# One-hot MLP on eight cores: the first group of indices as a broadcast load in place of a cast and a spread on TensorE

## The chip, the cores and the metric

The kernel runs on all eight cores of one Trainium2 chip, in two dies of four. Every core does the same work on its own 512 of 4096 samples and holds all weights; the cores exchange nothing. The metric is the device time of the slowest core in microseconds.

## What is computed

Each sample is 48 category numbers of 0 to 47. They are one-hot coded and go through an MLP with batch norm:

```
oh = one_hot(z, 48).reshape(4096, 48 * 48)
x = relu(bn1(oh @ w1.T + b1))            # 2304 -> 512
x = relu(bn2(x @ w2.T + b2))             # 512 -> 256
for i in range(2):
    h = relu(bn(x @ rw1[i].T + rb1[i]))  # 256 -> 256
    x = relu(bn(h @ rw2[i].T + rb2[i]) + x)
y = x @ wout.T + bout
```

## The kernel before

Activations are kept with features on the 128 partitions and the core's 512 samples along the free axis. The 2304 rows of w1 are cut into 18 chunks of 128. A chunk takes 16 positions of z (a *group*; there are three) and 8 categories: partition p of the one-hot chunk is 1 where z at position p mod 16 equals the category that belongs to p. Six chunks share a group and differ only in their categories, which stand in `cats`.

The first layer (`fc1_product`, line 223) is done in float32r with w1 split in two: `w1_hi`, a rounded copy that ScalarE makes (lines 360 and 364), and `w1_lo`, the rest, which VectorE makes by a subtraction that waits for `w1_hi` (line 435). For each chunk TensorE multiplies `w1_hi` and `w1_lo` into four accumulators of 128 features, 8 products of 512 columns, 144 in all. Chunks 0 to 2 are handled in halves of 256 features (`HALVED`), so that TensorE can start on the first half. VectorE makes the one-hot chunks (line 427) in nine slots.

All loads are issued by SP, in the order in which they stand in its program, on one queue: first the indices `z_rows`, then w1 in nine loads (`W1_LOADS`: 1, 1, 1, 1, 2, 3, 3, 3, 3 chunks, each chunk 256 KB), with the indices of group 1 and 2 (`z_wide`) behind loads 4 and 6, and last the vectors and the weights of the later layers. `z_wide` is a broadcast load: 16 rows of z are read eight times, so that they fill 128 partitions.

Group 0 comes another way. `z_rows` is loaded as it is, 16 rows; VectorE casts it to bf16 in two halves (line 479, `z_exact`); TensorE multiplies it by the 0/1 matrix `pick` (lines 299 and 302), which puts the 16 rows on 128 partitions of PSUM; VectorE compares these with the categories (lines 413 and 416). `pick` is made from an iota of GpSimd, and the unused rows of `z_exact` are cleared by GpSimd. Ahead of the spread TensorE runs five matmuls of 512 columns on constants (`WARM_UP`, line 296), and behind it five of 256 (`fill`, line 228); their results are not used.

After the first layer the dense layers follow in two halves of the samples, with batch norm on ScalarE and the residual sums on VectorE, and y is stored.

Of the kernel before, what the change touches and what calls it, by code (L numbers as in the profile page):

```python
# [5 lines left out]
ALU = mybir.AluOpType  # L6
# [3 lines left out]
I32 = mybir.dt.int32  # L10
BF16 = mybir.dt.bfloat16

P = 128
# [6 lines left out]
TB = B // CORES  # L20
# [28 lines left out]

WARM_UP = 5  # L50
FILL = TB // 2
assert sum(W1_LOADS) == CHUNKS and M1 == 2 * M2 and P == NG * CG
# [27 lines left out]
def mlp_kernel(nc, z_t, w1_t, dense_t, bn_vectors, wout_t, bout, y):  # L80
    with ExitStack() as ctx:
# [43 lines left out]

        z_in = sem("z_in")
        z_cleared = sem("z_cleared")
        z_exact_ready = sem("z_exact_ready")
        pick_index_set = sem("pick_index_set")
        pick_ready = sem("pick_ready")  # L130
        z_spread = sem("z_spread")
        z_wide_in = [sem(f"z_wide_in{g}") for g in range(1, GROUPS)]
        w1_in = [sem(f"w1_in{i}") for i in range(len(W1_LOADS))]
        vectors_in = sem("vectors_in")
# [39 lines left out]

        z_ps = even_ps[0]

        block = ctx.enter_context(nc.Block())

        @block.sync
        def _(sp):  # L180
            def load_w1(i):
                chunks = slice(W1_FIRST[i], W1_FIRST[i] + W1_LOADS[i])
                rows = slice(W1_FIRST[i] * P, (W1_FIRST[i] + W1_LOADS[i]) * P)
                sp.dma_start(w1_raw[:, chunks, :],  # L184
                             w1_t[rows, :].rearrange("(p c) h -> p c h", c=W1_LOADS[i])
                             ).then_inc(w1_in[i], 16)

            def load_z_wide(g):
                sp.dma_start(z_wide[:, g - 1, :], z_t[g * NG:(g + 1) * NG, :].partition_broadcast(CG)
                             ).then_inc(z_wide_in[g - 1], 16)  # L190
# [12 lines left out]
            early = slice(0, half + quarter)  # L203
            sp.dma_start(y[:, early], y_row[:, early]).then_inc(y_stored, 16)

            sp.wait_ge(y_stored, 16 * 2)

        @block.gpsimd
        def _(pool):

            nc.gpsimd.iota(cat_index[:, :], [[P, CGROUPS]], base=0,
                           channel_multiplier=1).then_inc(cat_index_set, 1)

            nc.gpsimd.iota(pick_index[:, :, :], [[0, CG], [1, NG]], base=0,
                           channel_multiplier=-1).then_inc(pick_index_set, 1)

            nc.gpsimd.memset(z_exact[:, :], 0.0).then_inc(z_cleared, 1)

        @block.tensor
        def _(pe):  # L220
# [4 lines left out]

            def fill(count):
                for _ in range(count):
                    nc.tensor.matmul(fc1_ps[M1 - 1][:, :FILL], one_w, one_rows[:, :FILL],
                                     start=True, stop=True)

            def fc1_halved_chunk(k):
                pe.wait_ge(onehot_ready, k + 2)
                for h, blocks in enumerate((range(0, M2), range(M2, M1))):

                    pe.wait_ge(w1_hi_ready, 2 * k + h + 1)
                    for m in blocks:
                        fc1_product(m, k, w1_hi, k == 0, False)
                    pe.wait_ge(w1_lo_ready, 2 * k + h + 1)
                    for m in blocks:
                        last = fc1_product(m, k, w1_lo, False, False)  # L240
                last.then_inc(onehot_used, 1)

            def fc1_chunk(k):

                pe.wait_ge(onehot_ready, k + 2)
                pe.wait_ge(w1_hi_ready, pieces_through(k))
                for m in range(M1):
                    fc1_product(m, k, w1_hi, False, False)

                pe.wait_ge(w1_lo_ready, pieces_through(k))  # L250
                for m in range(M1):
                    last = fc1_product(m, k, w1_lo, False, False)
                last.then_inc(onehot_used, 1)

            def fc1_last_chunks():

                pe.wait_ge(onehot_ready, CHUNKS + 1)
                pe.wait_ge(w1_hi_ready, pieces_through(CHUNKS - 1))
# [89 lines left out]
        def _(act):  # L348
# [8 lines left out]
            for k in range(HALVED):  # L357
                act.wait_ge(w1_in[LOAD_OF_CHUNK[k]], 16)
                for cols in HALVES:
                    nc.scalar.activation(w1_hi[:, k, cols], w1_raw[:, k, cols],  # L360
                                         ACT.Copy).then_inc(w1_hi_ready, 1)
            for k in range(HALVED, CHUNKS):
                act.wait_ge(w1_in[LOAD_OF_CHUNK[k]], 16)
                nc.scalar.activation(w1_hi[:, k, :], w1_raw[:, k, :],  # L364
# [45 lines left out]
        def _(dve):  # L410
            def make_first_onehot():
                dve.wait_ge(z_spread, 1)
                nc.vector.tensor_scalar(onehot[:, 0, :half], odd_ps[1][:, :half], cats[:, 0:1],
                                        None, ALU.is_equal).then_inc(onehot_ready, 1)
                dve.wait_ge(z_spread, 2)
                nc.vector.tensor_scalar(onehot[:, 0, half:], z_ps[:, half:], cats[:, 0:1],
                                        None, ALU.is_equal).then_inc(onehot_ready, 1)

            def make_onehot(k):
                g, cg = divmod(k, CGROUPS)  # L420
                if cg == 0:
                    dve.wait_ge(z_wide_in[g - 1], 16)
# [16 lines left out]
            def fold_batch_norm():  # L439
# [3 lines left out]
                def done(ins):  # L443
# [28 lines left out]

            dve.wait_ge(pick_index_set, 1)
            nc.vector.tensor_scalar(pick[:, :, :], pick_index[:, :, :], 0, None,
                                    ALU.is_equal).then_inc(pick_ready, 1)
            dve.wait_ge(z_in, 16)
            dve.wait_ge(z_cleared, 1)
            for cols in (slice(0, half), slice(half, TB)):
                nc.vector.tensor_copy(z_exact[:NG, cols], z_rows[:, cols]).then_inc(z_exact_ready, 1)
            dve.wait_ge(cat_step, 2)  # L480
            make_first_onehot()
            for k in range(HALVED):
                if k > 0:
                    make_onehot(k)
                for h, cols in enumerate(HALVES):
                    split_lo(k, cols, w1_in[LOAD_OF_CHUNK[k]], 2 * k + h + 1)
            for k in range(HALVED, CHUNKS):
                make_onehot(k)
                split_lo(k, slice(0, HD1), w1_in[LOAD_OF_CHUNK[k]], pieces_through(k))
            fold_batch_norm()  # L490
# [70 lines left out]
```

## Time and profile before

| | |
|---|---|
| median of 3 runs | 64.89 us (64.88 to 65.72) |
| the profiled execution, its own time | 64.61 us |
| its span, slowest core (core 2) | 62.8 us |
| spans of the eight cores | 61.7 to 62.8 us |
| TensorE busy | 59.9 us, 95% of the span |
| VectorE, ScalarE, GpSimd busy | 28.3, 26.1 and 1.0 us |
| DMA | 6.93 MB, mean 110 GB/s |

The span is the time from the first to the last instruction of a core; the device time has some 1.8 us more around it. Times in rows are microseconds from the start of the span. TensorE's busy time counts matmuls by modelled ends and these overlap, so the start-to-start time of products says more than their length. The rows come from the slowest core unless they say otherwise.

### The profile page before, as it was taken

The numbers are of one execution on the slowest core, as the hardware profiler recorded it, in microseconds if no ns is written. First come the engines' busy times: TensorE is split into PE (matmuls) and PEld (weight loads), VectorE is DVE, ScalarE is ACT, GpSimd is POOL, SyncE is SP. The second block draws the span as 40 slices with busy tenths as digits, with TensorE's granted clock in tenths as the row PEclk, the third lists the DMA queues.
The fourth block names the chain that finished last, engine by engine and source line by source line (L and its number), as shares of the span: only waits on it lengthen the run. The fifth ranks groups of instructions, "written<-read, shape, count | busy, mean of one in ns | idle before, by whom it ended". The sixth has DMA issues, their size and how long they took to land.

```text
span 62.8 us, 769 instructions; the slowest of 8 cores (61.7 to 62.8 us)
## 1 busy us (share of the span) xinstructions
PE 59.9 (95%) x276; PEld 48.0 (76%) x276; DVE 28.3 (45%) x68; ACT 26.1 (42%) x51; POOL 1.0 (2%) x7
## 2 busy tenths in 40 slices
PE   5999989999999999999999999999999999999970
PEld 1348857878888888888888888888888888889940
DVE  3459719579999899977000000000000055003880
ACT  5435044257580686010000456223056644852970
POOL 6000000000000000000000000000000000000000
PEclk9999999999999999999999999999999999999999
DMA  0399899999999995200000000000000000000000
GB/s 0 138 232 137 256 344 240 284 387 331 258 254 373 412 369 250 123 0 10 0 0 0 0 0 0 0 0 0 0 0 10 0 0 0 0 0 0 0 0 1
DMA packets 2041, 6.93 MB, mean 110 GB/s; under 512 B 484, under 2 KB 486, under 8 KB 1910
## 3 DMA queue, kind: packets, MB, share of 16 engines
q1 hardware_dynamic: 2036, 6.89, 36.0%
q8 instruction: 2, 0.03, 0.2%
q14 instruction: 1, 0.01, 0.0%
q10 hardware_dynamic: 2, 0.00, 0.0%
HBM read 6.89 MB, written 0.00 MB: 110 GB/s over the span
## 4 chain that ended last, share of the span: by engine, by line
PE 82%; DMA 10%; SPq 2%; ACT 1%; issue 1%; DVE 1%
PE fc_ps L223 47%; PE fc_ps L271 14%; PE even_ps L271 11%; DMA w_raw<-w_t 10%; PE odd_ps L271 5%; PE odd_ps L283 1%; PE fc_ps L283 1%; PE fc_ps L290 1%; SPq L184 1%; ACT w_hi L360 1%; SPq L192 1%; DVE y_row L512 1%; PE even_ps L290 1%
## 5 line engine op out<-in xcount | busy, mean ns | idle before, releaser
L223 PE MATMUL fc_ps<-onehot,w_hi 128*128 128x512 f32 x72 | 22.1, 402 | 0.2 <-ACT w_hi L360 0.2
L223 PE MATMUL fc_ps<-onehot,w_lo 128*128 128x512 f32 x72 | 21.4, 392 | 0.0
L223 PEld LDWEIGHTS fc_ps<-onehot,w_hi 128*128 128x128 f32 x72 | 13.5, 191 | 3.9 <-issue 0.8
L223 PEld LDWEIGHTS fc_ps<-onehot,w_lo 128*128 128x128 f32 x72 | 13.6, 190 | 3.2 <-DVE w_lo L435 0.2
L435 DVE TENSOR_TENSOR w_lo<-w_raw,w_hi 128x512 fp32r<-128x512 f32 (+1 forms) x21 | 12.6, 611 | 3.5 <-ACT w_hi L360 2.2
L498 DVE SCALAR_TENSOR_TENSOR presum<-even_ps,bn_scale,x 128x256 f32<-128x256 f32 x4 | 1.8, 484 | 25.2 <-PE even_ps L271 25.2
L364 ACT ACTIVATE w_hi<-w_raw 128x512 fp32r<-128x512 f32 x15 | 8.5, 623 | 6.6 <-DMA w_raw<-w_t 6.6
L350 ACT ACTIVATE h<-fc_ps,bn_shift,bn_scale 128x512 f32<-128x512 f32 x4 | 3.1, 780 | 8.9 <-PE fc_ps L223 8.9
L427 DVE TENSOR_SCALAR onehot<-z_wide,cats 128x512 fp32r<-128x512 int32 x12 | 5.8, 482 | 0.0
L395 ACT ACTIVATE x<-presum,bn_shift 128x256 f32<-128x256 f32 (+1 forms) x9 | 3.9, 471 | 3.3 <-DVE presum L498 3.2
L360 ACT ACTIVATE w_hi<-w_raw 128x256 fp32r<-128x256 f32 x6 | 2.1, 408 | 5.1 <-DMA w_raw<-w_t 5.1
L271 PE MATMUL odd_ps<-x,dense_w 128*128 128x256 f32 x16 | 3.8, 379 | 0.0
L271 PE MATMUL fc_ps<-x,dense_w 128*128 128x256 f32 x16 | 3.8, 379 | 0.0
L271 PE MATMUL even_ps<-hid,dense_w 128*128 128x256 f32 x16 | 3.8, 379 | 0.0
L427 DVE TENSOR_SCALAR onehot<-even_ps,cats 128x512 fp32r<-128x512 f32 x5 | 3.7, 745 | 0.0
L271 PE MATMUL fc_ps<-h,dense_w 128*128 128x256 f32 x16 | 3.6, 379 | 0.0
L271 PE MATMUL even_ps<-h,dense_w 128*128 128x256 f32 x16 | 3.6, 379 | 0.0
L271 PEld LDWEIGHTS even_ps<-h,dense_w 128*128 128x128 f32 x16 | 3.0, 190 | 0.4
L271 PEld LDWEIGHTS odd_ps<-x,dense_w 128*128 128x128 f32 x16 | 3.0, 190 | 0.4
L271 PEld LDWEIGHTS fc_ps<-h,dense_w 128*128 128x128 f32 x16 | 3.0, 190 | 0.4
L271 PEld LDWEIGHTS fc_ps<-x,dense_w 128*128 128x128 f32 x16 | 3.0, 190 | 0.4
L271 PEld LDWEIGHTS even_ps<-hid,dense_w 128*128 128x128 f32 x16 | 3.0, 190 | 0.4
(54 smaller groups left out, 33.7 us busy)
## 6 DMA issues: line engine op xcount, KB each, us to landing
w_raw<-w_t SPq DMA_DIRECT2D x4, 768.0 KB, 13.4
dense_w<-dense_t SPq DMA_DIRECT2D x1, 1536.0 KB, 18.6
w_raw<-w_t SPq DMA_DIRECT2D x4, 256.0 KB, 4.9
w_raw<-w_t SPq DMA_DIRECT2D x1, 512.0 KB, 9.2
z_wide<-z_t SPq DMA_DIRECT2D x2, 256.0 KB
vectors<-bn_vectors SPq DMA_DIRECT2D x1, 35.0 KB, 15.7
z_rows<-z_t SPq DMA_DIRECT2D x1, 32.0 KB, 1.7
wout<-wout_t SPq DMA_DIRECT2D x1, 1.0 KB, 15.3
```

What stands on the lines that cost most here:

```text
L184: sp.dma_start(w1_raw[:, chunks, :], w1_t[rows, :].rearrange("(p c) h -> p c h", c=W1_LOADS[i])).then_inc(w1_in[i], 16)
L223: return nc.tensor.matmul(fc1_ps[m][:, :], w[:, k, cols], onehot[:, k % SLOTS, :], start=first, stop=last)
L271: last = nc.tensor.matmul(out_ps[m][:, cols], dense_w[:, w_chunk + k, m * P:(m + 1) * P], src[:, k, cols], start=(k == 0), stop=(k == k_ch ...
L283: last = nc.tensor.matmul(out_ps[m][:, cols], dense_w[:, w_chunk + k, m * P:(m + 1) * P], src[:, k, cols], start=(k == 0), stop=(k == k_ch ...
L290: return nc.tensor.matmul(y_out[q], wout[:, m:m + 1], x[BLOCKS][:, m, quarters[q]], start=(m == 0), stop=(m == M2 - 1))
L350: return nc.scalar.activation(out, sums, ACT.Relu, bias=bn_shift[:, col:col + 1], scale=bn_scale[:, col:col + 1])
L360: nc.scalar.activation(w1_hi[:, k, cols], w1_raw[:, k, cols], ACT.Copy).then_inc(w1_hi_ready, 1)
L364: nc.scalar.activation(w1_hi[:, k, :], w1_raw[:, k, :], ACT.Copy).then_inc(w1_hi_ready, 1)
L395: nc.scalar.activation(x[i + 1][:, m, cols], presum[i][:, m, cols], ACT.Relu, bias=bn_shift[:, col:col + 1]).then_inc(x_ready[i + 1], 1)
L427: nc.vector.tensor_scalar(onehot[:, k % SLOTS, :], indices, cats[:, cg:cg + 1], None, ALU.is_equal).then_inc(onehot_ready, 1)
L435: nc.vector.tensor_tensor(w1_lo[:, k, cols], w1_raw[:, k, cols], w1_hi[:, k, cols].bitcast(F32), ALU.subtract).then_inc(w1_lo_ready, 1)
L498: nc.vector.scalar_tensor_tensor(presum[i][:, m, cols], sums[m][:, cols], bn_scale[:, col:col + 1], x[i][:, m, cols], ALU.mult, ALU.add).t ...
```

## The change

Group 0 is loaded like the other two: `z_wide` has three groups, and the load of group 0 is SP's first DMA. `z_rows`, `z_exact`, `pick`, the iota and the memset for them, the two casts, the two spread products and the fills are gone; `make_onehot(0)` makes the first one-hot chunk in one piece. There are eight warm-ups instead of five. Chunk 0 of w1 comes in two loads of 128 KB with a semaphore each (`w1_first_in`); on the host its halves are laid out one behind the other. `W1_LOADS` becomes 1, 1, 1, 1, 2, 1, 2, 3, 3, 3: chunk 6 is a load of its own, ahead of 7 and 8, and the two broadcasts stay behind loads 4 and 6.

```diff
-W1_LOADS = [1, 1, 1, 1, 2, 3, 3, 3, 3]
+W1_LOADS = [1, 1, 1, 1, 2, 1, 2, 3, 3, 3]
+FIRST_ROWS = P // 2
-WARM_UP = 5
-FILL = TB // 2
+WARM_UP = 8
...
-        z_rows = sb("z_rows", [NG, TB], I32)
-        z_wide = sb("z_wide", [P, GROUPS - 1, TB], I32)
-        z_exact = sb("z_exact", [P, TB], BF16)
-        pick_index = sb("pick_index", [P, CG, NG], I32)
-        pick = sb("pick", [P, CG, NG], BF16)
+        z_wide = sb("z_wide", [P, GROUPS, TB], I32)
...
+            def load_first_w1_half(h):
+                sp.dma_start(w1_raw[:, 0, HALVES[h]],
+                             w1_t[h * FIRST_ROWS:(h + 1) * FIRST_ROWS, :].rearrange(
+                                 "q (r c) -> (q r) c", r=2)).then_inc(w1_first_in[h], 16)
...
-            sp.dma_start(z_rows[:, :], z_t[:NG, :]).then_inc(z_in, 16)
-            for i in range(len(W1_LOADS)):
+            load_z_wide(0)
+            for h in range(len(HALVES)):
+                load_first_w1_half(h)
+            for i in range(1, len(W1_LOADS)):
                 load_w1(i)
...
-            nc.gpsimd.iota(pick_index[:, :, :], [[0, CG], [1, NG]], base=0,
-                           channel_multiplier=-1).then_inc(pick_index_set, 1)
-            nc.gpsimd.memset(z_exact[:, :], 0.0).then_inc(z_cleared, 1)
...
-            pe.wait_ge(pick_ready, 1)
-            pe.wait_ge(z_exact_ready, 1)
-            nc.tensor.matmul(odd_ps[1][:, :half], pick[:, :, :].rearrange("n c g -> n (c g)"),
-                             z_exact[:, :half], start=True, stop=True).then_inc(z_spread, 1)
-            pe.wait_ge(z_exact_ready, 2)
-            nc.tensor.matmul(z_ps[:, :], pick[:, :, :].rearrange("n c g -> n (c g)"),
-                             z_exact[:, :], start=True, stop=True).then_inc(z_spread, 1)
-            fill(5)
...
-                act.wait_ge(w1_in[LOAD_OF_CHUNK[k]], 16)
-                for cols in HALVES:
+                for h, cols in enumerate(HALVES):
+                    act.wait_ge(w1_landed(k, h), 16)
...
-                indices = z_ps[:, :] if g == 0 else z_wide[:, g - 1, :]
-                nc.vector.tensor_scalar(onehot[:, k % SLOTS, :], indices,
+                nc.vector.tensor_scalar(onehot[:, k % SLOTS, :], z_wide[:, g, :],
```

In SP's program, where `w_raw` is `w1_raw` and `w_t` is w1 in HBM, the head of the queue changes like this (before with -, after with +):

```order
-L192 DMA z_rows<-z_t 16x512
-L184 DMA w_raw<-w_t 128x512 x4
+L174 UNCONDITIONAL_BRANCH
+L189 DMA z_wide<-z_t 128x1x512
+L177 DMA w_raw<-w_t 128x256 x2
+L184 DMA w_raw<-w_t 128x512 x3
 L184 DMA w_raw<-w_t 128x1024
 L189 DMA z_wide<-z_t 128x1x512
-L184 DMA w_raw<-w_t 128x1536 x2
+L184 DMA w_raw<-w_t 128x512
+L184 DMA w_raw<-w_t 128x1024
 L189 DMA z_wide<-z_t 128x1x512
```

A load of 128 partitions by 512 numbers now stands ahead of all of w1, and chunk 0 takes two issues.

On VectorE, before, from the cast of the indices to the first split of w1:

```order
L474 TENSOR_SCALAR pick<-pick_index 128x128 [waits pick_index_set]
L479 CAST z_exact<-z_rows 16x256 [waits z_cleared,z_in]
L479 CAST z_exact<-z_rows 16x256
L413 TENSOR_SCALAR onehot<-odd_ps,cats 128x256 [waits z_spread,cat_step]
L416 TENSOR_SCALAR onehot<-even_ps,cats 128x256 [waits z_spread]
L435 TENSOR_TENSOR w_lo<-w_raw,w_hi 128x256 [waits w1_hi_ready,w1_in0] x2
```

and after, at the same place:

```order
L447 CAST cats<-cat_shifted 128x6 [waits cat_step]
L403 TENSOR_SCALAR onehot<-z_wide,cats 128x512 [waits z_wide_in0,cat_step]
L411 TENSOR_TENSOR w_lo<-w_raw,w_hi 128x256 [waits w1_hi_ready,w1_first_in0]
L411 TENSOR_TENSOR w_lo<-w_raw,w_hi 128x256 [waits w1_hi_ready,w1_first_in1]
L403 TENSOR_SCALAR onehot<-z_wide,cats 128x512
```

Five instructions ahead of the first split have become one, which waits for the broadcast load alone, and the two halves of chunk 0 are waited for apart.

On TensorE, before, from the warm-ups to the first products of the layer:

```order
L296 MATMUL fc_ps<-const-bfloat16-1.0 128x512 x5
L299 MATMUL odd_ps<-z_exact,pick 128x256 [waits z_exact_ready,pick_ready]
L302 MATMUL even_ps<-z_exact,pick 128x512 [waits z_exact_ready]
L228 MATMUL fc_ps<-const-bfloat16-1.0 128x256 x5
L223 MATMUL fc_ps<-onehot,w_hi 128x512 [waits w1_hi_ready,onehot_ready]
```

and after:

```order
L289 MATMUL fc_ps<-const-bfloat16-1.0 128x512 x8
L221 MATMUL fc_ps<-onehot,w_hi 128x512 [waits w1_hi_ready,onehot_ready]
L221 MATMUL fc_ps<-onehot,w_hi 128x512
L221 MATMUL fc_ps<-onehot,w_lo 128x512 [waits w1_lo_ready]
L221 MATMUL fc_ps<-onehot,w_lo 128x512
```

Between the warm-ups and the first product there is now nothing.

## Rows read from the trace of the kernel before

**Rows 1.** Chain of waits in order of time: start us, us, what.

```profile
2.10 6.59 DMA w_raw<-w_t
...
9.28 29.62 PE fc_ps L223 x128
...
60.86 0.34 DVE y_row L512
```

**Rows 2.** Timeline of TensorE: start us, us, engine, line, operation, tiles, count [idle before].

```profile
0.78 2.29 PE L296 MATMUL fc_ps<-const-bfloat16-1.0 128*128 128x512 bf16 x5 [0.78 <-PEq L554]
...
4.72 1.17 PE L223 MATMUL fc_ps<-onehot,w_hi 128*128 128x512 f32 x2
5.71 0.65 PE L223 MATMUL fc_ps<-onehot,w_lo 128*128 128x512 f32 x2
6.20 0.63 PE L223 MATMUL fc_ps<-onehot,w_hi 128*128 128x512 f32 x2
6.66 0.62 PE L223 MATMUL fc_ps<-onehot,w_lo 128*128 128x512 f32 x2
...
9.28 0.70 PE L223 MATMUL fc_ps<-onehot,w_hi 128*128 128x512 f32 x2 [0.16 <-ACT w_hi L360]
```

**Rows 3.** Chain of waits of the fastest core, in order of time.

```profile
core 1 of [0, 1, 2, 3, 4, 5, 6, 7], span 61.7 us
...
4.77 33.00 PE fc_ps L223 x144
```

**Rows 4.** Timeline of VectorE, the way of group 0.

```profile
2.49 0.48 DVE L479 CAST z_exact<-z_rows 16x256 bf16<-16x256 int32 x2 [0.74 <-DMA z_rows<-z_t]
...
3.80 0.47 DVE L416 TENSOR_SCALAR onehot<-even_ps,cats 128x256 fp32r<-128x256 f32 x1
```

**Rows 5.** Timeline of ScalarE: copies of w1, each starting when its load lands.

```profile
4.16 1.37 ACT L360 ACTIVATE w_hi<-w_raw 128x256 fp32r<-128x256 f32 x4 [1.93 <-DMA w_raw<-w_t]
8.71 0.72 ACT L360 ACTIVATE w_hi<-w_raw 128x256 fp32r<-128x256 f32 x2 [3.19 <-DMA w_raw<-w_t]
...
14.55 1.68 ACT L364 ACTIVATE w_hi<-w_raw 128x512 fp32r<-128x512 f32 x3 [1.16 <-DMA w_raw<-w_t]
16.86 1.68 ACT L364 ACTIVATE w_hi<-w_raw 128x512 fp32r<-128x512 f32 x3 [0.64 <-DMA w_raw<-w_t]
20.92 1.68 ACT L364 ACTIVATE w_hi<-w_raw 128x512 fp32r<-128x512 f32 x3 [2.38 <-DMA w_raw<-w_t]
22.88 1.68 ACT L364 ACTIVATE w_hi<-w_raw 128x512 fp32r<-128x512 f32 x3 [0.28 <-DMA w_raw<-w_t]
```

**Rows 6.** Costliest groups of the page: busy us, mean ns of one.

```profile
L427 DVE TENSOR_SCALAR onehot<-z_wide,cats 128x512 fp32r<-128x512 int32 x12 | 5.8, 482 | 0.0
...
L360 ACT ACTIVATE w_hi<-w_raw 128x256 fp32r<-128x256 f32 x6 | 2.1, 408 | 5.1 <-DMA w_raw<-w_t 5.1
...
L427 DVE TENSOR_SCALAR onehot<-even_ps,cats 128x512 fp32r<-128x512 f32 x5 | 3.7, 745 | 0.0
```

**Rows 7.** DMA issues of the page: count, KB each, us to landing.

```profile
z_wide<-z_t SPq DMA_DIRECT2D x2, 256.0 KB
...
z_rows<-z_t SPq DMA_DIRECT2D x1, 32.0 KB, 1.7
```

**Rows 8.** Timeline of SP's issues.

```profile
0.74 0.37 SPq L192 DMA_DIRECT2D z_rows<-z_t  x1
1.18 2.30 SPq L184 DMA_DIRECT2D w_raw<-w_t  x5
3.52 0.75 SPq L189 DMA_DIRECT2D z_wide<-z_t  x1
```

**Rows 9.** Stretches: length, busy by engine, granted clock, DMA share, GB/s.

```profile
3.00:4.00 1.00, 1.00 (x6) 0.57 (x5) 0.60 (x2) 0.00 (x0) 0.00 (x0) 1.00 1.28 379
4.00:7.00 3.00, 3.00 (x12) 2.14 (x11) 2.60 (x7) 1.37 (x4) 0.00 (x0) 1.00 0.89 128
16.86:20.92 4.06, 4.06 (x20) 3.32 (x19) 4.06 (x10) 1.68 (x3) 0.00 (x0) 1.00 1.03 316
```

More of the change, by code:

```diff
@@ L124, in mlp_kernel @@
         odd_ps = [psum(f"odd_ps{m}") for m in range(M2)]
[L126 to L133, printed above, removed]
+        z_wide_in = [sem(f"z_wide_in{g}") for g in range(GROUPS)]
+        w1_first_in = [sem(f"w1_first_in{h}") for h in range(len(HALVES))]
+        w1_in = [sem(f"w1_in{i}") for i in range(1, len(W1_LOADS))]
         vectors_in = sem("vectors_in")
@@ L173, in mlp_kernel, with w1_landed @@
                  even_ps[0][Y_ROW:Y_ROW + 1, quarters[3]]]
-        z_ps = even_ps[0]
+        def w1_landed(k, h=0):
+            if k == 0:
+                return w1_first_in[h]
+            return w1_in[LOAD_OF_CHUNK[k] - 1]
         block = ctx.enter_context(nc.Block())
@@ L185, in load_w1 @@
                              w1_t[rows, :].rearrange("(p c) h -> p c h", c=W1_LOADS[i])
-                             ).then_inc(w1_in[i], 16)
+                             ).then_inc(w1_in[i - 1], 16)
             def load_z_wide(g):
-                sp.dma_start(z_wide[:, g - 1, :], z_t[g * NG:(g + 1) * NG, :].partition_broadcast(CG)
-                             ).then_inc(z_wide_in[g - 1], 16)
-            sp.dma_start(z_rows[:, :], z_t[:NG, :]).then_inc(z_in, 16)
-            for i in range(len(W1_LOADS)):
+                sp.dma_start(z_wide[:, g, :], z_t[g * NG:(g + 1) * NG, :].partition_broadcast(CG)
+                             ).then_inc(z_wide_in[g], 16)
+            load_z_wide(0)
+            for h in range(len(HALVES)):
+                load_first_w1_half(h)
+            for i in range(1, len(W1_LOADS)):
                 load_w1(i)
@@ L224, in fc1_product @@
                                         start=first, stop=last)
[L226 to L229, printed above, removed]
             def fc1_halved_chunk(k):
-                pe.wait_ge(onehot_ready, k + 2)
+                pe.wait_ge(onehot_ready, k + 1)
                 for h, blocks in enumerate((range(0, M2), range(M2, M1))):
@@ L243, in fc1_chunk @@
             def fc1_chunk(k):
-                pe.wait_ge(onehot_ready, k + 2)
+                pe.wait_ge(onehot_ready, k + 1)
                 pe.wait_ge(w1_hi_ready, pieces_through(k))
@@ L255, in fc1_last_chunks @@
             def fc1_last_chunks():
-                pe.wait_ge(onehot_ready, CHUNKS + 1)
+                pe.wait_ge(onehot_ready, CHUNKS)
                 pe.wait_ge(w1_hi_ready, pieces_through(CHUNKS - 1))
@@ L362, in _ @@
             for k in range(HALVED, CHUNKS):
-                act.wait_ge(w1_in[LOAD_OF_CHUNK[k]], 16)
+                act.wait_ge(w1_landed(k), 16)
                 nc.scalar.activation(w1_hi[:, k, :], w1_raw[:, k, :],
@@ L410, in _ @@
         def _(dve):
[L411 to L417, printed above, removed]
             def make_onehot(k):
@@ L421, in make_onehot @@
                 if cg == 0:
-                    dve.wait_ge(z_wide_in[g - 1], 16)
+                    dve.wait_ge(z_wide_in[g], 16)
                 if k >= SLOTS:
                     dve.wait_ge(onehot_used, k - SLOTS + 1)
-                indices = z_ps[:, :] if g == 0 else z_wide[:, g - 1, :]
-                nc.vector.tensor_scalar(onehot[:, k % SLOTS, :], indices,
+                nc.vector.tensor_scalar(onehot[:, k % SLOTS, :], z_wide[:, g, :],
                                         cats[:, cg:cg + 1], None,
@@ L471, in _ @@
             nc.vector.tensor_copy(cats[:, :], cat_shifted[:, :]).then_inc(cat_step, 1)
[L473 to L479, printed above, removed]
             dve.wait_ge(cat_step, 2)
-            make_first_onehot()
             for k in range(HALVED):
-                if k > 0:
-                    make_onehot(k)
+                make_onehot(k)
                 for h, cols in enumerate(HALVES):
-                    split_lo(k, cols, w1_in[LOAD_OF_CHUNK[k]], 2 * k + h + 1)
+                    split_lo(k, cols, w1_landed(k, h), 2 * k + h + 1)
             for k in range(HALVED, CHUNKS):
                 make_onehot(k)
-                split_lo(k, slice(0, HD1), w1_in[LOAD_OF_CHUNK[k]], pieces_through(k))
+                split_lo(k, slice(0, HD1), w1_landed(k), pieces_through(k))
             fold_batch_norm()
@@ L539 @@
         dense += [get("rw1")[i].T.reshape(M2, P, HD2), get("rw2")[i].T.reshape(M2, P, HD2)]
+    first = chunks[0].reshape(P, len(HALVES), HD1 // 2).transpose(1, 0, 2).reshape(P, HD1)
+    loads = [first] + [chunks[start:start + n].transpose(1, 0, 2).reshape(n * P, HD1)
+                       for start, n in zip(W1_FIRST[1:], W1_LOADS[1:])]
     arrays = {
         "z_t": np.asarray(inputs["r_z"]).T[:, :TB],
-        "w1_t": np.concatenate([chunks[first:first + n].transpose(1, 0, 2).reshape(n * P, HD1)
-                                for first, n in zip(W1_FIRST, W1_LOADS)], axis=0),
+        "w1_t": np.concatenate(loads, axis=0),
         "dense_t": np.concatenate(dense, axis=0).transpose(1, 0, 2),
```

## The prediction, made before the changed kernel ran

> **What bounds the kernel now.** I read the chain of waits first. On the slowest core it runs from the first DMA issues to the landing of chunk 2 of w1 at 8.69 us, through one ScalarE copy, and then through TensorE without a break: the 128 products of chunks 2 to 17 start at 9.28 and take 29.62 us, 0.231 us each, and every later layer follows at once until the last row of y [rows 1]. Span minus landing is 62.8 - 8.69 = 54.1 us, and no other wait stands in that stretch: **on this core a microsecond by which chunk 2 lands later is a microsecond of the program.**
>
> TensorE's own rows [rows 2] show what came before: five warm-up matmuls, the two spread products, five short fills, and chunk 0 from 4.72. Its first pair of products took 0.99 us to the start of the next pair, the second 0.49, and later pairs 0.46: the first ones run at about half the rate, as the warm-ups do (2.29 us for five of 512 columns, 0.46 us each, which is near the 1.2 GHz level, while 0.23 us a product is near 2.4 GHz). The windows print a granted clock of 1.00 even there [rows 9], so I read the level from the products' spacing. Chunk 1 was done by about 9.1, and TensorE then waited 0.16 us for chunk 2. So two bounds lie close together here: TensorE's work from its start (4.72), and chunk 2's landing. The landing wins by a little. On the fastest core it does not: there all 144 products of the first layer run in one piece from 4.77, at 0.229 us each, and the span is 61.7 [rows 3].
>
> Now the chain the change removes [rows 4]: VectorE casts the indices at 2.49, and the second half of chunk 0's one-hot matrix starts at 3.80 and takes 0.47, so the matrix is there at 4.27. ScalarE got chunk 0 of w1 only at 4.16 [rows 5] and needs 0.41 us for its first half [rows 6]: both inputs of the first product are ready within 0.3 us of each other, and that chain is worth next to nothing by itself.
>
> **The change, part by part.**
>
> *Removed:* two casts, one comparison that makes `pick`, two spread products, five fills, an iota and a memset. None is followed by an instruction that waits only for it, once the first product waits for w1; credit 0. One-hot matrices of group 0 are then read from SBUF. Group 1 and 2 already are, at 482 ns against 745 ns [rows 6]; that saves five times 0.26 us on VectorE, which has idle time before its own work in this stretch and is not in the chain; credit 0. Without that cover it would be worth those 0.26 us once, ahead of chunk 0.
>
> *Added at the head of SP's queue:* `z_wide` for group 0, 256 KB, in place of `z_rows`, 32 KB [rows 7]. All of w1 queues behind it. Its issue takes about 0.75 us against 0.37 [rows 8], so every later issue moves back by 0.38 us; splitting chunk 0 adds one more issue, 0.46 us, ahead of chunks 1 and 2. Chunk 2's issue then starts at 2.10 + 0.84 = 2.9 us [rows 1], well before the queue can reach it, so these 0.84 us cost nothing beyond the 0.38 us by which the first bytes may start later.
>
> *What the transfer costs:* the trace has the same transfer, for group 2, between two equal loads of w1. ScalarE's copies mark the landings [rows 5]: the loads of three chunks land at 14.55, 16.86, 20.92 and 22.88 us, 2.31 and 1.96 us apart without a broadcast between them and 4.06 us with it. The broadcast costs 4.06 - 2.14 = 1.92 us. The plain rate would make it 256 KB at 379 GB/s, 0.69 us [rows 9]. That stretch of 4.06 us moved 316 GB/s, 1.28 MB, where the broadcast and the load behind it are 1.05 MB: other loads went ahead while these two were held up, so the broadcast does not use the queue's whole width. I take 1.92, the row of the same form in the same queue, less the 0.09 us that 32 KB of `z_rows` takes at 379 GB/s: **+1.83 us**. Bounds: 0.6 us (0.69 - 0.09) if at the empty head of the queue it goes at the plain rate, and 2.2 us (1.83 + 0.38) if its longer issue also delays the first byte.
>
> The Trainium skill, "DMA: Bandwidth & Descriptors", section "Rules for kernel authors", says that a leading broadcast dimension of c copies confines a DMA to at most c of the 16 engines; here c is 8. The 316 GB/s that ran past the broadcast agree with it. By that rule alone the price would be twice 0.69 less 0.09, 1.3 us, and the sum 65.9 us, an estimate; the measured row is larger and I keep it.
>
> *Chunk 0 in two loads:* its first half lands a half load earlier, 128 KB at 379 GB/s, 0.35 us. That starts TensorE 0.35 us earlier than it would otherwise, but does not bring chunk 2. *Chunk 6 alone:* before, it came with 7 and 8 at 14.55 us. Chunk 6 is wanted four chunks after chunk 2, at 11.1 + 7.4 = 18.5 us in the changed kernel. The broadcasts add 1.83 us to 14.55, giving 16.4 even without the smaller load: hidden either way, credit 0; without this cover a whole load of 768 KB would cost up to its 2.1 us. *Eight warm-ups:* eight at 0.46 us from 0.78 end at about 4.4; nothing waits for them.
>
> *Sum.* Chunk 0's first half lands at 4.16 + 1.83 - 0.35 = 5.6, is copied in 0.41, and TensorE starts at about 6.2 instead of 4.72. The one-hot matrix needs the indices, which land a load of chunk 0 (0.69) ahead of 5.99, so at 5.3 + 0.48 = 5.8: not last. Chunks 0 and 1 take 3.7 us and end at 9.9. Chunk 2 lands at 8.69 + 1.83 = 10.5, and TensorE takes it up at 11.1. So the landing still ends last, by 1.2 us, and the end moves by the whole 1.83: span 64.6, and with the 1.81 us that lie around the span in this execution (64.61 - 62.8) **66.4 us**. The profiled execution is 0.28 us under the median of 64.89, so this is 1.8 us above its own time and 1.5 us (2.3%) above the median.
>
> **Rivals.**
>
> *The broadcast is nearly free at the head of the queue (not slower).* For it: no other transfer of this core is in flight there, while the measured one ran in a full queue. Price 0.6 us: chunk 2 lands at 9.3, TensorE takes it up at 9.9, span 63.4, **65.2 us**. It decides where the added delay stays below 1.3 us; at that point the time is 2% up on the profiled execution. Against it: the same form was dear where it could be measured.
>
> *The slow stretch behind chunk 1 does not come back (not slower).* Between 4 and 7 us the queue moves only 128 GB/s, against 379 before it [rows 9]: 384 KB took 3.0 us instead of 1.0, and nothing in the trace says whether that belongs to these loads or to their moment. Without it chunk 2 lands at 8.5 even at the full price, and TensorE, from 6.2, reaches it at 9.9 by itself; with the 53.5 us that follow the start of chunk 2 (62.8 - 9.28) the span is 63.4, again **65.2 us**. Against it: every core will still fill its queue at once.
>
> *The clock.* Warm-ups end at 4.4 and chunk 0 starts at 6.2; before, that time had the spread products and the fills, and the first products ran at half rate all the same [rows 2]. If TensorE stays at the lower clock for chunks 0 and 1, their 16 products take 0.43 us or more, 6.9 us from 6.2: chunk 2 starts at 13.1 instead of 11.1, 2.0 us more, **68.4 us**. Less of it hides in the wait for chunk 2. "TensorE: Matmul & The Clock Gate" of the Trainium skill, section "What's actually happening", says that the slow clock is the default and that activity releases it, which is why a pause matters here. Against it: with nothing but short fills before them, the rate rose within the first four products of chunk 0.
>
> *Faster.* Only if the indices and the first half come so early that no core waits again: the fastest core of before had neither the slow start nor the wait, span 61.7 [rows 3], plus 1.81: **63.5 us**. It needs 224 KB more ahead of w1 to arrive in no time.
>
> **How the numbers follow.** Forecast (a delay of 1.3 to 2.3 us) 0.52, of which 0.36 above 2% and 0.16 within; the two that end at 65.2 together 0.31 (0.19 for the cheap broadcast, 0.12 for the stretch); the clock 0.13; faster 0.04. A difference of 2%, 1.3 us, is about what a measurement of this kernel can tell from none. So slower 0.36 + 0.13 = 0.49, same 0.16 + 0.31 = 0.47, faster 0.04. The range reaches from just under the 65.2 of these two, for the spread of the cores, to the upper bound of the broadcast and part of the clock's price: 64.8 to 67.6.
>
> **What would show it.** In the changed profile: the first copy of chunk 0 at 5 to 6 us instead of 4.16, chunk 2's copy at 10 to 11 instead of 8.71, a TensorE wait of about 1 us ahead of chunk 2, then an unbroken run at 0.231 us a product. A first copy before 4.8 would speak for the cheap broadcast; chunk 2 landing at its old time, though chunk 0 is late, for a slow stretch of those loads alone. Wrong altogether if TensorE waits for a later chunk or the early products stay slow past chunk 1.

## The result, and the profile after

| | before | after |
|---|---|---|
| median of 6 runs | 65.31 us (64.71 to 66.3) | 68.69 us (67.67 to 69.37) |
| ratio | 1 | **1.048**, interval 1.041 to 1.056 |
| profiled execution, its own time | 64.61 us | 68.81 us |
| its span, slowest core | 62.8 us (core 2) | 67.0 us (core 5) |
| spans of the eight cores | 61.7 to 62.8 us | 64.0 to 67.0 us |
| first product of the first layer, mean of 8 cores (lowest to highest) | 4.67 us (4.37 to 5.04) | 6.52 us (5.86 to 7.24) |
| first layer, from its first product to the next layer, mean of 8 cores | 33.6 us (33.2 to 34.2) | 34.9 us (33.8 to 35.8) |

The ratio, here and in the experiments, compares only the fast runs of both kernels, so it is not the quotient of the medians, and the profiled execution after (68.81 us) is slower than any of these. The change makes the kernel 4.8% slower. The prediction was 66.4 us in a range of 64.8 to 67.6: slower was forecast, but by half of what came. The last two rows hold the whole loss: the first layer starts later **and** takes longer; the layers behind it take what they took (23.9 us on the slowest core in both).

The chain of waits of the changed kernel, slowest core, in order of time (start us, us, what), answers to [rows 1]:

```profile
0.74 0.76 SPq L189
...
1.57 5.09 DMA w_raw<-w_t
...
6.68 0.43 ACT w_hi L345
...
7.24 35.84 PE fc_ps L221 x144
43.07 3.45 PE even_ps L264 x16
```

The first DMA issue is now the broadcast (0.76 us), and the chain waits for the first half of chunk 0 until 6.65 instead of for chunk 2 until 8.69. All 144 products then stand in it as one piece: behind its first product nothing in the first layer waits for w1 any more, and so it is on all eight cores. On the slowest core before, the first product stood at 4.72 [rows 2] and the next layer began at 9.28 + 29.62 = 38.90 [rows 1]. So of the 4.17 us by which the next layer is late, 7.24 - 4.72 = 2.52 us are the later start, and 35.83 - 34.18 = 1.65 us are a longer first layer.

TensorE's rows of the changed kernel in order of time, same core (start us, us, engine, line, operation, tiles, count, idle time before and what ended it), answer to [rows 2]:

```profile
0.78 3.57 PE L289 MATMUL fc_ps<-const-bfloat16-1.0 128*128 128x512 bf16 x8 [0.78 <-PEq L523]
7.24 1.19 PE L221 MATMUL fc_ps<-onehot,w_hi 128*128 128x512 f32 x2 [2.89 <-ACT w_hi L345]
8.23 1.05 PE L221 MATMUL fc_ps<-onehot,w_lo 128*128 128x512 f32 x2
...
12.49 0.82 PE L221 MATMUL fc_ps<-onehot,w_hi 128*128 128x512 f32 x2
13.15 0.63 PE L221 MATMUL fc_ps<-onehot,w_lo 128*128 128x512 f32 x2
13.61 0.62 PE L221 MATMUL fc_ps<-onehot,w_hi 128*128 128x512 f32 x2
```

The warm-ups end at 4.35, TensorE stands idle for 2.89 us, and then pairs of products start 0.85 to 0.99 us apart until 12.49, and 0.46 us apart from 13.15 on: some 13 products run at half the rate. Before, that was over after the first pair [rows 2]. The same thing on core 1, where the records of the clock caught it (windows of that core: from:to, length, busy us of PE, PEld, DVE, ACT and POOL, granted clock, DMA share, GB/s):

```profile
4.40:6.20 1.80, 0.00 (x0) 0.00 (x0) 0.49 (x1) 0.50 (x2) 0.00 (x0) 1.00 1.22 229
6.26:6.96 0.70, 0.69 (x3) 0.53 (x4) 0.70 (x3) 0.21 (x1) 0.00 (x0) 1.00 0.89 187
6.97:10.37 3.40, 3.40 (x10) 2.66 (x9) 2.23 (x8) 1.93 (x5) 0.00 (x0) 0.50 1.02 289
10.38:14.00 3.62, 3.62 (x17) 2.95 (x17) 2.35 (x6) 1.30 (x3) 0.00 (x0) 1.00 1.02 269
```

On this core TensorE had nothing to do from the end of its warm-ups until 6.26; 0.7 us after it starts again, the granted clock falls to 0.50, the 1.2 GHz level, and stays there for 3.4 us although TensorE is busy all the time. The Trainium skill, "TensorE: Matmul & The Clock Gate", section "What's actually happening", says that the slow clock is the default and that activity releases it; these rows agree. On core 5 the clock is printed as 1.00 throughout, and only the spacing of the products shows the level.

The cores do not all go this way. On cores 1, 2, 6 and 7 the first products run at full rate and then lose it. On cores 3, 4 and 5 the warm-ups run at half rate to the end (3.57 us for eight) and the first products too, so there the rate had not risen before the pause. Core 0 has the same slow warm-ups and a pause as well, and no slow products:

```profile
0.78 3.57 PE L289 MATMUL fc_ps<-const-bfloat16-1.0 128*128 128x512 bf16 x8 [0.78 <-PEq L523]
6.30 0.70 PE L221 MATMUL fc_ps<-onehot,w_hi 128*128 128x512 f32 x2 [1.95 <-ACT w_hi L345]
6.84 0.63 PE L221 MATMUL fc_ps<-onehot,w_lo 128*128 128x512 f32 x2
```

Its first layer takes 33.8 us, the shortest of the eight. What makes the cores differ, these rows do not show.

When the loads land is read from the rows of the engines that wait for them, in order of time, core 5. VectorE's first one-hot waits for the indices (answer to [rows 4]):

```profile
6.55 0.49 DVE L403 TENSOR_SCALAR onehot<-z_wide,cats 128x512 fp32r<-128x512 int32 x1 [5.18 <-DMA z_wide<-z_t]
```

ScalarE's copies of chunks 0, 1 and 2, two halves in a row (answer to [rows 5]):

```profile
6.68 0.72 ACT L345 ACTIVATE w_hi<-w_raw 128x256 fp32r<-128x256 f32 x2 [4.45 <-DMA w_raw<-w_t]
8.03 0.72 ACT L345 ACTIVATE w_hi<-w_raw 128x256 fp32r<-128x256 f32 x2 [0.63 <-DMA w_raw<-w_t]
9.89 0.72 ACT L345 ACTIVATE w_hi<-w_raw 128x256 fp32r<-128x256 f32 x2 [1.14 <-DMA w_raw<-w_t]
```

The indices and the first half of chunk 0 land within 0.13 us of each other, 2.5 us after chunk 0 landed before (4.16). Chunk 2 is taken up at 9.89, only 1.2 us later than before (8.71), while TensorE is still at its slow products and can't use it. The queue catches up in between (windows of core 5, answer to [rows 9]):

```profile
2.00:3.00 1.00, 1.00 (x4) 0.44 (x3) 0.00 (x0) 0.22 (x2) 0.00 (x0) 1.00 0.36 29
3.00:4.00 1.00, 1.00 (x4) 0.17 (x2) 0.00 (x0) 0.00 (x0) 0.00 (x0) 1.00 0.68 181
4.00:7.00 3.00, 0.35 (x1) 0.00 (x0) 0.45 (x1) 0.32 (x2) 0.00 (x0) 1.00 1.08 248
```

181 GB/s instead of 379 between 3 and 4 us, but 248 instead of 128 between 4 and 7.

### The profile page after: what moved, and what is told of

Its sections match the earlier page's. It is cut to its first block, busy times and chain, and to the rows that moved or that the text cites. A ratio compares the mean times of both kernels' runs of the same rounds, so it can differ in the third digit from the quotient of the medians.

```text
span 67.0 us, 755 instructions; the slowest of 8 cores (64.0 to 67.0 us)
## 1 busy us (share of the span) xinstructions
PE 61.3 (92%) x272; PEld 49.3 (74%) x272; DVE 26.0 (39%) x64; ACT 26.3 (39%) x51; POOL 0.3 (1%) x5
## 3 DMA queue, kind: packets, MB, share of 16 engines
q1 hardware_dynamic: 2428, 7.12, 34.7%
## 4 chain that ended last, share of the span: by engine, by line
PE 86%; DMA 8%; SPq 1%; ACT 1%; DVE 1%; issue 0%
PE fc_ps L221 53%; PE fc_ps L264 13%; PE even_ps L264 10%; DMA w_raw<-w_t 8%; PE odd_ps L264 5%; PE odd_ps L276 1%; PE fc_ps L276 1%; PE fc_ps L283 1%; SPq L189 1%; ACT w_hi L345 1%; DVE y_row L479 1%; PE even_ps L283 0%
## 5 line engine op out<-in xcount | busy, mean ns | idle before, releaser
L221 PE MATMUL fc_ps<-onehot,w_hi 128*128 128x512 f32 x72 | 23.0, 416 | 2.9 <-ACT w_hi L345 2.9
L221 PE MATMUL fc_ps<-onehot,w_lo 128*128 128x512 f32 x72 | 22.7, 411 | 0.0
L221 PEld LDWEIGHTS fc_ps<-onehot,w_hi 128*128 128x128 f32 x72 | 14.5, 203 | 7.0 <-DVE onehot L403 3.8
L221 PEld LDWEIGHTS fc_ps<-onehot,w_lo 128*128 128x128 f32 x72 | 14.4, 200 | 3.3
L403 DVE TENSOR_SCALAR onehot<-z_wide,cats 128x512 fp32r<-128x512 int32 x18 | 8.7, 481 | 5.2 <-DMA z_wide<-z_t 5.2
L289 PE MATMUL fc_ps<-const-bfloat16-1.0 128*128 128x512 bf16 x8 | 3.6, 628 | 0.8 <-PEq L523 0.8
```

The lines of the kernel that those rows point to most:

```text
L221: return nc.tensor.matmul(fc1_ps[m][:, :], w[:, k, cols], onehot[:, k % SLOTS, :], start=first, stop=last)
L403: nc.vector.tensor_scalar(onehot[:, k % SLOTS, :], z_wide[:, g, :], cats[:, cg:cg + 1], None, ALU.is_equal).then_inc(onehot_ready, 1)
```

## The experiments

Two things were to be told apart: the later start (what makes it: the load, its form, its place, the removed work?) and the slow products (a matter of the pause on TensorE?). Ratios are to the kernel before, run on the same chip beside each.

**Sixteen warm-ups in the changed kernel.** They fill the pause with work; the loads stay as they are.

```diff
-WARM_UP = 8
+WARM_UP = 16
```

> The changed kernel with 16 warm-up matmuls instead of 8; nothing else moves. In the changed kernel TensorE idles from 4.35 to 7.24 us on the slowest core, and its first 12 to 13 products then run at half rate, so that the 144 products of the first layer take 35.84 us instead of 33.0 to 33.8. Theory A (two terms: a late start by the load, and a clock that the pause costs): the first products come at about 0.23 us each on nearly all cores, the 144 products take under 34 us, the start stays at 6.3 to 7.5 us, and the ratio to the kernel before falls from 1.048 to 1.02 to 1.035. Rival B (the load alone, the slow products are not due to the pause): no change, 1.04 to 1.06.

Measured: 66.47 us, ratio 1.020 (1.008 to 1.032). TensorE's rows, slowest core (3):

```profile
0.78 6.01 PE L289 MATMUL fc_ps<-const-bfloat16-1.0 128*128 128x512 bf16 x16 [0.78 <-PEq L523]
7.47 0.72 PE L221 MATMUL fc_ps<-onehot,w_hi 128*128 128x512 f32 x2 [0.69 <-ACT w_hi L345]
8.02 0.63 PE L221 MATMUL fc_ps<-onehot,w_lo 128*128 128x512 f32 x2
```

The first products start no earlier (6.26 to 7.47, mean 6.78 against 6.52). On five cores TensorE comes straight from the warm-ups, and on some the warm-ups hold it up: on core 6 the first product stands at 6.66, though its copy began at 5.34. But the products run at full rate from the first or second pair on, and the first layer takes 33.2 to 33.6 us on all eight cores. So the slow products come from the work that is missing ahead of them. On cores 3, 4 and 5 of the changed kernel that can be the pause or the small number of warm-ups; this run changes both at once and does not tell them apart. The loss is 4.8% with the slow products and 2.0% without. Which part of it is the larger stays open: the interval here reaches to 3.2%, and in the rows of the slowest cores the later start is the larger, 2.52 against 1.65 us.

**The kernel before without its five fills.** The counterpart: a pause where there was none, and the loads left as they were.

```diff
-            fill(5)
```

> The kernel before without the five fills of 256 columns between the spread and chunk 0; nothing else moves, and TensorE then has a pause of about 0.8 to 1.2 us there. Theory A (a pause ahead of chunk 0 costs the clock): more of the first products come at half rate, the first layer takes 0.5 to 1.5 us longer on the slowest core, ratio 1.005 to 1.03. Rival B (a pause of this length costs nothing): ratio 0.995 to 1.005.

Measured: 66.37 us, ratio 1.020 (1.015 to 1.025). TensorE's rows, slowest core (0):

```profile
3.29 0.63 PE L302 MATMUL even_ps<-z_exact,pick 128*128 128x512 bf16 x1
4.76 1.19 PE L223 MATMUL fc_ps<-onehot,w_hi 128*128 128x512 f32 x2 [0.84 <-ACT w_hi L359]
5.76 1.05 PE L223 MATMUL fc_ps<-onehot,w_lo 128*128 128x512 f32 x2
...
10.02 0.67 PE L223 MATMUL fc_ps<-onehot,w_hi 128*128 128x512 f32 x2
```

The start is that of before (4.42 to 4.91). On four cores the products then stay slow and the first layer takes 34.7 to 36.3 us; on the other four it takes 33.2 to 33.8. The length of the pause does not decide which: core 1 has slow products after 0.61 us without work, core 6 has none after 1.16. The fills, whose results nobody uses and which I had credited with nothing, were worth 2%.

**The kernel before with one more broadcast load.** 256 KB that nobody reads go behind `z_rows`; cast, spread, fills and the loads of w1 stay.

```diff
+            sp.dma_start(z_unused[:, :], z_t[:NG, :].partition_broadcast(CG)).then_inc(z_unused_in, 16)
             for i in range(len(W1_LOADS)):
```

> The kernel before, whole, with one broadcast load of 256 KB more directly behind the indices, into a tile that nobody reads. It adds the load of the change without taking the cast, the spread and the fills away. Theory A (the load is the whole cause, and the way that was removed is worth nothing): w1 comes as late as in the changed kernel, first copy at 5.5 to 7 us, TensorE pauses behind the fills for 1 to 2 us and loses the clock, ratio 1.035 to 1.06. Rival: the fills keep the clock up and the loss is the late start alone, ratio 1.015 to 1.03.

Measured: 69.22 us, ratio 1.070 (1.062 to 1.078). TensorE's rows, slowest core (5):

```profile
3.56 1.27 PE L232 MATMUL fc_ps<-const-bfloat16-1.0 128*128 128x256 bf16 x5
7.71 1.19 PE L227 MATMUL fc_ps<-onehot,w_hi 128*128 128x512 f32 x2 [2.88 <-ACT w_hi L364]
8.70 1.05 PE L227 MATMUL fc_ps<-onehot,w_lo 128*128 128x512 f32 x2
```

The load alone brings all of it: a first copy at 6.09 to 7.15, a pause behind the fills, and slow products on seven cores (core 1 runs at full rate behind a pause of 2.36 us). Nothing that the change removed is needed to explain its loss.

**The indices of group 0 laid out on 128 rows, plain load.** The changed kernel, but with the same 256 KB read from an array that holds the 16 rows eight times.

```diff
-            load_z_wide(0)
+            sp.dma_start(z_wide[:, 0, :], z_first).then_inc(z_wide_in[0], 16)
```

> The changed kernel, but group 0 of the indices is laid out on 128 rows in HBM by the host, and loaded as one plain 128 by 512 load of the same 256 KB at the same place in the queue. It tells what the broadcast form costs from what the bytes cost. Theory A (the form is dear: 8 copies of 16 rows): the indices land 1 to 1.5 us earlier than the 5.1 to 6.5 us of the changed kernel, TensorE starts at about 5.2 to 5.8, ratio 1.02 to 1.035. Rival C (256 KB ahead of w1 cost that much in any form): the start stays at 6.3 to 7.2, ratio 1.04 to 1.06.

Measured: 67.19 us, ratio 1.032 (1.022 to 1.042). VectorE's first one-hot, slowest core (5):

```profile
4.23 0.49 DVE L403 TENSOR_SCALAR onehot<-z_wide,cats 128x512 fp32r<-128x512 int32 x1 [2.86 <-DMA z_wide<-z_first]
```

ScalarE's copies of chunks 0, 1 and 2 on that core:

```profile
4.84 0.72 ACT L345 ACTIVATE w_hi<-w_raw 128x256 fp32r<-128x256 f32 x2 [2.60 <-DMA w_raw<-w_t]
8.35 0.72 ACT L345 ACTIVATE w_hi<-w_raw 128x256 fp32r<-128x256 f32 x2 [2.80 <-DMA w_raw<-w_t]
10.79 0.72 ACT L345 ACTIVATE w_hi<-w_raw 128x256 fp32r<-128x256 f32 x2 [1.72 <-DMA w_raw<-w_t]
```

The first one-hot starts at 3.75 in the mean of the cores (3.49 to 4.23) instead of 5.81 (5.15 to 6.55): **the broadcast form costs 2.06 us over a plain load of the same size.** Only a part of it reaches the end. TensorE starts earlier (4.32 to 5.46, mean 4.81 against 6.52), but chunk 1 is taken up at 8.35 on this core, later than in the changed kernel; TensorE then waits for chunks 1 and 2, on other cores for the second half of chunk 0, and its first layer takes 35.1 to 36.3 us. Of the 1.71 us of earlier start, 1.0 us is left where the first layer ends.

**The broadcast inside out.** Again the changed kernel; the 16 rows are now the slowest dimension of all three broadcasts and their eight copies the inner one. The categories of a chunk and the rows of w1 are permuted to match.

```diff
-                sp.dma_start(z_wide[:, g, :], z_t[g * NG:(g + 1) * NG, :].partition_broadcast(CG)
+                sp.dma_start(z_wide[:, g, :], z_t[g * NG:(g + 1) * NG, :].unsqueeze(1).broadcast_to([NG, CG, TB])
```

> The changed kernel with all three broadcasts turned inside out: each of the 16 rows is written to 8 neighbouring partitions, so that the slowest dimension of the load is 16 and not 8; the rows of w1 inside a chunk are laid out to match, and two small VectorE instructions more make the categories. The same rows are still read 8 times each. Theory D (the slowest dimension of 8 confines the load to half of the DMA engines): as e2_plain, start at 5.2 to 5.8, ratio 1.02 to 1.035, and the loads of w1 around the other two broadcasts come closer together too. Rival E (reading the same rows 8 times is what is slow): as the changed kernel, 1.04 to 1.06.

Measured: 68.88 us, ratio 1.061 (1.044 to 1.077). VectorE's first one-hot on core 7, one of three with the longest span:

```profile
4.35 0.49 DVE L404 TENSOR_SCALAR onehot<-z_wide,cats 128x512 fp32r<-128x512 int32 x1 [2.91 <-DMA z_wide<-z_t]
```

TensorE's first products on that core:

```profile
5.28 0.71 PE L222 MATMUL fc_ps<-onehot,w_hi 128*128 128x512 f32 x2 [1.08 <-ACT w_hi L346]
5.83 0.62 PE L222 MATMUL fc_ps<-onehot,w_lo 128*128 128x512 f32 x2
7.51 1.22 PE L222 MATMUL fc_ps<-onehot,w_hi 128*128 128x512 f32 x2 [1.05 <-ACT w_hi L346]
8.53 1.05 PE L222 MATMUL fc_ps<-onehot,w_lo 128*128 128x512 f32 x2
```

The one-hot starts at 4.54 in the mean (3.99 to 4.93), 1.27 us earlier than in the changed kernel. So of the 2.06 us, 1.27 go with the order of the dimensions and 0.79 stay; that the 0.79 are the price of reading the same rows eight times is likely, but not shown. The direction agrees with the rule of the Trainium skill, "DMA: Bandwidth & Descriptors", section "Rules for kernel authors", on a leading broadcast dimension. The time does not follow: the second half of chunk 0 comes late, the pause only moves to after the first four products, and the slow products follow it.

**The broadcast issued by ScalarE, on a queue of its own.** So that w1 need not stand behind it.

```diff
-            load_z_wide(0)
...
+            act.dma_start(z_wide[:, 0, :], z_t[:NG, :].partition_broadcast(CG)).then_inc(z_wide_in[0], 16)
```

> The changed kernel, with the broadcast of group 0 issued by ScalarE at its start and no longer ahead of w1 in SP's queue. Theory A (the place at the head of w1's queue is the harm): the first copy of w1 starts at 3.5 to 4.5 us instead of 5.3 to 6.7, the indices land at 4.5 to 5.5, TensorE starts at 5.1 to 6.1, ratio 1.01 to 1.035. Rival S (the 256 KB take their time from w1 on any queue, since the same engines move them): first copy after 5 us, ratio 1.035 to 1.055.

Measured: 69.52 us, ratio 1.060 (1.049 to 1.071). The chain of waits, slowest core (1):

```profile
0.74 6.50 DMA z_wide<-z_t
...
7.35 0.50 DVE onehot L403
...
7.89 35.87 PE fc_ps L220 x144
```

The first half of chunk 0 is copied at 3.24 to 3.88, without the broadcast ahead of it; its second half only at 5.46 to 6.94. The first one-hot starts at 5.35 to 7.35, 6.36 in the mean against 5.81 in the changed kernel, and on five cores it now ends the wait. The price is not one of the place in the queue alone: the transfer itself is slow, and with w1 beside it it ends 0.55 us later.

**The small parts.** First chunk 0 in two loads and chunk 6 alone, put into the kernel before.

```diff
-W1_LOADS = [1, 1, 1, 1, 2, 3, 3, 3, 3]
+W1_LOADS = [1, 1, 1, 1, 2, 1, 2, 3, 3, 3]
...
-            for i in range(len(W1_LOADS)):
+            for h in range(len(HALVES)):
+                load_first_w1_half(h)
+            for i in range(1, len(W1_LOADS)):
```

> The kernel before with two parts of the change alone: chunk 0 in two loads and chunk 6 in a load of its own. Theory A: TensorE starts 0 to 0.3 us earlier, chunk 2 still lands last on the slowest core; ratio 0.99 to 1.01. Rival F (one more issue ahead of chunks 1 and 2 and smaller packets delay them): ratio above 1.01.

Measured: 65.68 us, ratio 1.012 (1.007 to 1.017). ScalarE's copies of chunks 0, 1 and 2 on core 7, which ends last with core 4:

```profile
3.33 0.82 ACT L374 ACTIVATE w_hi<-w_raw 128x256 fp32r<-128x256 f32 x2 [1.10 <-DMA w_raw<-w_t]
7.44 0.72 ACT L374 ACTIVATE w_hi<-w_raw 128x256 fp32r<-128x256 f32 x2 [3.29 <-DMA w_raw<-w_t]
9.97 0.72 ACT L374 ACTIVATE w_hi<-w_raw 128x256 fp32r<-128x256 f32 x2 [1.81 <-DMA w_raw<-w_t]
```

Two windows of that core, with the columns as above:

```profile
3.50:5.00 1.50, 1.50 (x8) 1.08 (x7) 1.50 (x5) 0.65 (x2) 0.00 (x0) 1.00 0.19 3
4.20:5.00 0.80, 0.80 (x6) 0.64 (x4) 0.80 (x4) 0.00 (x0) 0.00 (x0) 1.00 0.00 0
```

Chunk 0 is there earlier, but the queue then stands still, 3 GB/s from 3.5 to 5.0 us, and chunk 1 is taken up only at 6.7 to 7.5 on all eight cores. What is won on the first half is lost on the second chunk.

Then the other way round: the changed kernel with the loads of w1 as they were.

```diff
-W1_LOADS = [1, 1, 1, 1, 2, 1, 2, 3, 3, 3]
+W1_LOADS = [1, 1, 1, 1, 2, 3, 3, 3, 3]
...
-                sp.dma_start(w1_raw[:, 0, HALVES[h]],
-                             w1_t[h * FIRST_ROWS:(h + 1) * FIRST_ROWS, :].rearrange(
-                                 "q (r c) -> (q r) c", r=2)).then_inc(w1_first_in[h], 16)
+                sp.dma_start(w1_raw[:, 0, :], w1_t[:P, :]).then_inc(w1_first_in[0], 16)
...
-            for h in range(len(HALVES)):
-                load_first_w1_half(h)
+            load_first_w1_half(0)
```

> The changed kernel with the loads of w1 as they were before: chunk 0 in one load, chunk 6 together with 7 and 8. It prices the two small parts of the change inside it. Theory A (they are worth a half load of chunk 0, 0.35 us, at most): the first copy of w1 starts 0.1 to 0.4 us later than the 5.3 to 6.7 us of the changed kernel, chunks 6 to 8 are still in time, ratio to the kernel before 1.045 to 1.06. Rival: the small loads cost something themselves, and without them it is faster, ratio under 1.04.

Measured: 68.48 us, ratio 1.056 (1.050 to 1.061), against 1.048 (1.041 to 1.056) for the change. The first copy stands at 6.33 in the mean instead of 5.96: the half load brings 0.37 us of landing, as worked out. In the time the intervals meet: the middle values lie half a microsecond apart, and a difference is not shown. With whole loads in both, the first copy is earlier here than in the kernel before with the added broadcast (6.33 against 6.54 in the mean), where `z_rows` still stands ahead of it.

And chunk 1 instead of chunk 0 in two loads, in the kernel before, to see whether the standstill belongs to a number of loads or to a moment.

```diff
-                load_w1(i)
+                if i == SPLIT:
+                    load_split(0, w1_in[i])
+                    load_split(1, split_in)
+                else:
+                    load_w1(i)
```

> The kernel before with chunk 1 of w1 in two loads, one for each half, and chunk 0 whole. In the kernel before the queue stands nearly still from 4.1 to 5.3 us, ahead of chunk 2; with chunk 0 split it stood still from 3.5 to 5.2, ahead of chunk 1. Theory G (it stops after a number of packets, of which a split load has twice as many): it stops in the middle of chunk 1, whose second half lands after 6 us; TensorE waits there and the ratio is 1.00 to 1.015. Rival H (it stops at a moment): both halves of chunk 1 land by 5.0 us and the stop comes ahead of chunk 2 as before; ratio 0.995 to 1.005.

Measured: 65.29 us, ratio 1.007 (1.003 to 1.011). On six cores the second half of chunk 1 is taken up only after 6.1 us, on two it comes with the first. The queue itself is slow at the same moment as in the kernel before: on core 0 it moves 23 GB/s from 4.5 to 5.0 us, where the kernel before moves 0. So the moment did not move here, though with chunk 0 in two loads it came earlier, and what sets it is not settled.

**Chunks 1 and 2 issued by ScalarE, in the kernel before.** If the standstill belongs to SP's queue, another queue goes round it.

```diff
+BY_ACT = (1, 2)
...
-                load_w1(i)
+                if i not in BY_ACT:
+                    load_w1(i)
...
+            for i in BY_ACT:
+                act.dma_start(w1_raw[:, i, :], w1_t[i * P:(i + 1) * P, :]).then_inc(w1_in[i], 16)
```

> The kernel before, with the loads of chunks 1 and 2 issued by ScalarE at its start, on ScalarE's own queue, instead of by SP. In the kernel before SP's queue stands nearly still from 4.1 to 5.3 us, and chunk 2 lands at 6.8 to 8.7. Theory Q (the stop belongs to the queue): chunk 2 on the second queue lands by 6 us, TensorE never waits for it, ratio 0.98 to 0.995. Rival R (it belongs to the memory or to the moment): chunk 2 lands at 6.5 us or later all the same, and chunks 0 and 2 now share the rate, ratio 0.995 to 1.02.

Measured: 69.30 us, ratio 1.059 (1.049 to 1.069). Chunk 0, still on SP's queue, is now taken up at 5.7 to 6.8 instead of 4.16, and the slow products are back on seven cores. Chunks 1 and 2 are there when their turn comes: the six copies run back to back. A standstill shows on some cores only: core 4 moves 8 GB/s from 4.0 to 4.5 us, core 5 more than 200 in every half microsecond from 2 to 7 us.

**Chunk 2 alone by ScalarE.** `BY_ACT` is `(2,)` instead of `(1, 2)`.

> As e9_act_queue, but chunk 2 alone is issued by ScalarE; chunk 1 stays on SP's queue. Theory Q: chunk 2 lands by 6 us and chunk 1 by 5.5, ratio 0.98 to 0.995. Rival R: chunk 2 takes rate from chunks 0 and 1, which land later than 4.2 and 5 us, ratio 0.995 to 1.02.

Measured: 66.49 us, ratio 1.012 (1.000 to 1.023). ScalarE copies it right behind chunk 1 at 6.0 to 7.6, before TensorE wants it, but `z_rows` and chunk 1 come later for it: the wait has moved. The standstill stays: core 1 moves 0 GB/s from 4.5 to 5.0 us. None of the eleven kernels beats the one before.

## Why the prediction was right or wrong

*What bounds the kernel* was read rightly: in the first 9 us everything hangs on loads, and the chain behind them is rigid. The removed cast and spread were off the path, as said: with them kept and only the load added, the time is no better. The fills, credited with nothing as well, were not off it: without them the kernel before takes 2.0% longer.

*The price of the broadcast*, +1.83 us, was **mis-sized, and this is the first step that failed**. The first half of chunk 0 was put at 5.6; it came at 6.65 on the slowest core, so the price there is 2.5 + 0.35 = 2.85 us, above the bound of 2.2. In the mean of the cores it is smaller: with chunk 0 whole, the first copy stands at 6.33 against 4.08 before, 2.25 us, 0.42 more than forecast. And the cores have spread: first products lie 1.38 us apart instead of 0.67, and the slowest one sets the time. The row that the price was taken from was also read too far: the 316 GB/s hold the broadcast itself, and of the 1.28 MB only 0.23 are other loads than it and the one behind it. The rival "nearly free at the head of the queue" fell: an empty queue is no better place for this form.

*Chunk 2* went wrong in the other direction. It was put at 10.5 and came at 9.87; the slow stretch of 128 GB/s did not come back (248 GB/s from 4 to 7 us). That rival was half right in its mechanism, and wrong in what follows: the earlier chunk met a TensorE that was not ready for it.

*"The landing still ends last, by 1.2 us"* is **the second step that failed**, and the dearer one. This wait of 1.2 us was to be the cover for all that is slow in chunks 0 and 1. It never came: chunk 2 was early, the start late, and the products ran at half rate, so that the start itself and the slow products stand on the path. The clock had been put down as a rival with 0.13, at 68.4 us; the measured 68.69 is that rival's mechanism, with a start 1.0 us later than it assumed and 13 slow products instead of 16 on the slowest core. These two partly cancel (+1.0 and some -0.6 us), so that the number fits this well is in part luck. The argument against it ("with nothing but short fills before them, the rate rose within the first four products") was the wrong way round: the fills helped it to rise. Without them the kernel before loses its rate too, on half of its cores. With sixteen warm-ups the time is 66.47 us, almost the forecast 66.4, and that is luck as well: there too the start ends last, and nothing waits for chunk 2.

*The warm-ups*, "nothing waits for them": true, and beside the point. What counts is whether TensorE works until the first product comes. Eight end at 4.35 and the product comes at 7.24; sixteen end at 6.79 with the product at 7.47, and 2.8 of the 4.8% are gone. What a single pause will cost can't be told from its length: the products came at full rate behind 2.36 us without work (core 1 with the added broadcast) and at half rate behind 0.61 (core 1 without the fills).

*The small parts.* The split of chunk 0 gave the 0.35 us of landing that the sum had (0.37). Chunk 6 alone was not run by itself; in the changed kernel nothing waits for it.

## What to carry to other kernels

When a change delays the first load, ask what TensorE does meanwhile: matmuls on constants up to the first real product are cheap as long as they end before that product could start, and a pause ahead of it can be paid a second time in products at half rate, as on seven of eight cores here. A delay and a slow clock add up unless a wait behind them covers both, so work out that cover from the latest start and the earliest landing, and not from one core's middle values. A small load that is spread on chip by idle engines can be better than a larger broadcast load at the head of the queue that all weights share.

## What was not expected of the hardware

- The broadcast of 16 rows to 128 partitions at the head of the queue lands 2.06 us later than a plain load of the same 256 KB (first one-hot at 5.81 against 3.75, mean of the cores); 1.27 us of it go away when the 16 rows are the slowest dimension (4.54).
- After a pause the granted clock did not fall at once: on core 1 of the changed kernel TensorE had been idle since its warm-ups, the clock was still 1.00 for the first 0.7 us of products and then 0.50 for 3.4 us of unbroken work. On core 0 the warm-ups were slow, and behind 1.95 us without work the products came at full rate.
- With plain loads at the head of the queue, hardly any byte moves for a while (3 GB/s from 3.5 to 5.0 us on core 7 with chunk 0 in two loads; 25 and 29 GB/s from 4.0 to 5.0 us on core 1 with the plain load of the indices). Chunk 0 in two loads brings it earlier, a second queue did not avoid it on every core, and the changed kernel does not show it. What it is stays open.
